# Splitting the fp32 operands of a hidden-layer product into two fp32r parts in a GNN, linear-attention and MoE kernel

## The chip, the cores and the metric

One Trainium2 chip, one core. The metric is the device time of one execution in microseconds (us). The kernel before has a median of 2796.35 us over three runs (2794.38 to 2796.47). The engines are TensorE (PE, its weight loads shown as PEld), VectorE (DVE), ScalarE (ACT), GpSimd (POOL) and SyncE (SP). Each follows its own list of instructions in order and waits on semaphores that the others raise.

## What is computed

A layernorm of 3125 nodes of width 256 feeds two branches, which are added to the input, and a mixture of experts follows.

```python
xn = _layernorm(x, axis=-1)
x = x + _L0_gnn_ref(xn, edge_attr_3, src, dst, ...) + _L0_mix_ref(xn[None], ...)[0]
x = x + _L0_ffn_ref(_layernorm(x, axis=-1)[None], ...)[0]

# graph branch: 100000 edges, gathered by src and summed by dst
m = jnp.concatenate([h[edge_src], w], axis=1)
tmp = jax.nn.relu(m @ W1.T + b1)
h_N = jax.ops.segment_sum(tmp, edge_dst, num_segments=h.shape[0])

# mixer branch, 4 layers
for i in range(DEPTH):
    h = _layernorm(x, ln1_g[i], ln1_b[i])
    x = x + _linear_attn(h, Wq[i], Wk[i], Wv[i], Wo[i], bo[i])
    h = _layernorm(x, ln2_g[i], ln2_b[i])
    x = x + (jax.nn.gelu(h @ W1[i] + b1[i], approximate=False) @ W2[i] + b2[i])
```

The change touches the product `h @ W1[i]`, 256 by 1024, in each of the four layers.

## The kernel before

The 3125 nodes are 25 tiles of 125 rows, in 5 groups of 5 tiles. A layer of the mixer has three parts: `first`, five groups, which sums up keys and values; a middle part, in which the matrix `M_s` is made; and `second`, five groups, which computes the attention's output and the MLP. The last group of a layer (`last=True`) has no next group to prepare.

The graph branch runs inside this as **edge steps**: 500 edges each, 8 of them in a group of `second` (`step(0)` to `step(7)`), 224 in the program. For one edge step:

- POOL issues four indirect DMAs (`group` in `pool_edges`, L423) that gather 125 rows each of `P_d` into `G`, which has room for two steps. The first two of step n+2 wait until the DVE has read the first half of step n's rows, the last two until it has read the second half. Before every eighth it copies the next offsets into `stage` (L414).
- PE makes two products of the edge attributes (`pe_edges`, L362). It then sums the step before (`pe_sums`, L354 and L355, fp32r operands, 256 columns), which waits for `zl` and `onehot` of that step.
- The DVE adds the gathered rows (`z`, L402, one instruction for each half), adds the sums of the step before to `agg` (L382), forms `zl` (L376) and `onehot` (L389).
- ACT forms `zr` (L370) between the two, again by halves. `zr` and `zl` are the fp32r high part and the rest of relu(z).

A group of `second` goes, on PE: five transposes of `qe`, five products with `M_s`, `step(0)`, five transposes of `hn`, then for each of the NF = 8 slices f of the hidden layer two products (tiles 0 to 2 together, 375 columns, and tiles 3 and 4, 250 columns), each over two halves k of the contraction, with `step(1)` to `step(4)` behind f = 0, 2, 4 and 6. Then come the transposes and the query products of the next group, `step(5)`, and the five rows of the second product, with `step(6)` and `step(7)` among them. Results of transposes and of W1 products go through three PSUM banks in turn (`RING`); a bank is free again once ACT has read it, since PE waits on `ring_act`.

ACT turns the transposes of `hn` into features `TT` (L801, scale and shift of the layernorm, two instructions for a tile), and the W1 products into `hid` by Gelu (L892). Its `zr` of step i+1 stands in its list behind the Gelus of f = 2i and ahead of those of f = 2i+1.

The DVE, in its list, has the residual and statistics, the five `hn` (L1512), `step(0)`, `step(1)`, the five `hn` of the next group (L1359), `step(2)` to `step(4)`, the queries (L1456, L1458), `step(5)` and the rest.

The order is written out by hand in each engine's function; there is no planner.

Of the kernel before, what the change touches and what calls it, by code (L numbers as in the profile page):

```python
# [11 lines left out]
def build(nc, x, src, dst, edge_attr, gnn_W1, gnn_b1, gnn_W2,  # L12
# [3 lines left out]
    ALU, ACT, AX = mybir.AluOpType, mybir.ActivationFunctionType, mybir.AxisListType  # L16
# [49 lines left out]
    with ExitStack() as ctx:  # L66
        def sb(name, shape, dt=f32):
            return ctx.enter_context(nc.sbuf_tensor(name, shape, dt))

        def over(name, shape, dt):  # L70


            with nc.sbuf_tensor(name, shape, dt) as tensor:
                return tensor
# [4 lines left out]
        def sem(name):  # L79
            return ctx.enter_context(nc.semaphore(name))  # L80
# [12 lines left out]
        Wq_s, Wk_s, Wv_s, Wo_s = (sb(f"W{n}_s", [128, KD, D]) for n in "qkvo")  # L93


        W1_s = sb("W1_s", [128, KD, FF])
        W2_s = sb("W2_s", [128, NF, D])
        lnp = sb("lnp", [128, L * 8])
# [6 lines left out]
        Wst = sb("Wst", [128, 4 * D], bf16)  # L105

        hn = sb("hn", [T, GT, D])
        es = sb("es", [T, GT, D])
        qe = sb("qe", [T, GT, D])

        inv_tile = over("inv_tile", [T, NT, 2 * MT], bf16)
        PAD = PC[0][1] * T
        TTW = GT * T + 1
        TT = sb("TT", [128, KD, TTW])
        xT_all = over("xT", [128, 2, KD, 128], f32)
        xT_room = sb("xT_room", [128, 2 * KD * 128])
        QT = sb("QT", [128, KD, GT * T])
        V5 = sb("V5", [T, GT, KD, 129])
        eT = sb("eT", [128, KD, GT * T])
        hid = sb("hid", [128, NF, GT * T])  # L120
        M_s = sb("M_s", [128, KD, D])
# [172 lines left out]
        hn_done = sem("hn_done")  # L294
        wA_in, wQ_in, wF_in = sem("wA_in"), sem("wQ_in"), sem("wF_in")

        a_stat, a_aggr, a_mv, a_std, a_rstd = (sem(n) for n in ("a_stat", "a_aggr", "a_mv", "a_std", "a_rstd"))
        b_stat, b_aggr, b_std, b_rstd = (sem(n) for n in ("b_stat", "b_aggr", "b_std", "b_rstd"))
        l_init, k_max, m_new, nb_done, cd_done, m_cp, corr_done = (sem(n) for n in (
# [483 lines left out]
        def _(act):  # L783
# [49 lines left out]
            with act.Fori(0, L) as l:  # L833
# [37 lines left out]
                uM, rM = l * RING_L + (RING_A + RING_M), l * ROW_L + (ROW_A + ROW_M)  # L871
                edges(l * EG_L + (EG_FIRST + EG_M), 0)
                copy_tile(uM, 0, ctxT[:, :, :], 128)
                q_softmax(rM, l * NG)
                edges(l * EG_L + (EG_FIRST + EG_M), 1)

# [98 lines left out]
        def _(pe):  # L975
# [75 lines left out]
            with pe.Fori(0, L) as l:  # L1051
# [65 lines left out]


                pe.wait_ge(wF_in, l * 32 + 32)
                pe.sem_inc(settle_pe, 1)  # L1120

                def second(g, last=False):
# [16 lines left out]
                    for f in range(NF):  # L1139
                        part = slice(128 * f, 128 * f + 128)  # L1140
                        for pc, (a, b) in enumerate(PC):
                            loc = 2 * GT + 2 * f + pc
                            if f == 0:
                                pe.wait_ge(ring_act, u0 + (GT + b + 1))
                            to = slot(u0 + loc, loc)
                            for k in range(KD):
                                ins = pe.matmul(to[:, 0:(b - a) * T], W1_s[:, k, part], TT[:, k, TT_PIECES[pc]],  # L1147
                                                start=k == 0, stop=k == KD - 1)
                            ins.then_inc(ring_full, 1)
                        if f % 2 == 0:  # L1150
                            step(f // 2 + 1)
# [111 lines left out]
        def _(dve):  # L1263
# [127 lines left out]
                dve.wait_ge(a_out[i], len(range(i, AC, AB)) * 48)  # L1391
            dve.wait_ge(xn_out, 16)


            with dve.Fori(0, L) as l:
                dve.wait_ge(a_std, l + 1)
# [75 lines left out]
                                  ALU.mult).then_inc(cn_done, 1)  # L1472
                edges(eM, eM, 0)
                queries(rM, 0, l * NG)
                q_softmax(l * NG)
                dve.wait_ge(rk_done, l + 1)
                for h in range(KD):
# [4 lines left out]
                def second(g, last=False):  # L1482
# [28 lines left out]
                    for j in range(GT):  # L1511
                        dve.tensor_scalar(hn[:, j, :], tile(X, g * GT + j), mv5b[:, j, 0:1], rs5b[:, j:j + 1],  # L1512
                                          ALU.subtract, ALU.mult).then_inc(hn_done, 1)
                    step(0)
                    step(1)
                    if not last:
# [215 lines left out]
```

## Time and profile before

| | |
|---|---|
| median of 3 runs | 2796.35 us |
| profiled execution | 2794.38 us |
| its span in the profile | 2792.6 us |
| PE busy | 2204.5 us, 79% |
| DVE busy | 1592.0 us, 57% |
| POOL busy | 1337.1 us, 48% |
| ACT busy | 1063.5 us, 38% |
| granted TensorE clock, mean | 0.906 of 2.4 GHz |

How to read it: the span is the time between the first and the last instruction of the profiled execution. Busy shares are averages over stages with different limits. In the timeline each row has its start, its length, engine, line, operation, what is written and read, and how many instructions the row merges. In square brackets stands how long the engine had been idle before it and which instruction's semaphore ended that. Fp32 and fp32r both read as f32 on PE.

### The profile page before, as it was taken

The numbers are of one execution on the slowest core, as the hardware profiler recorded it, in microseconds if no ns is written. First come the engines' busy times: TensorE is split into PE (matmuls) and PEld (weight loads), VectorE is DVE, ScalarE is ACT, GpSimd is POOL, SyncE is SP. The second block draws the span as 40 slices with busy tenths as digits, with TensorE's granted clock in tenths as the row PEclk, the third lists the DMA queues.
The fourth block names the chain that finished last, engine by engine and source line by source line (L and its number), as shares of the span: only waits on it lengthen the run. The fifth ranks groups of instructions, "written<-read, shape, count | busy, mean of one in ns | idle before, by whom it ended". The sixth has DMA issues, their size and how long they took to land. (4 is left out here: it accounts for less than half of the span.)

```text
span 2792.6 us, 43955 instructions
## 1 busy us (share of the span) xinstructions
PE 2204.5 (79%) x10622; PEld 1790.6 (64%) x10622; DVE 1592.0 (57%) x3709; ACT 1063.5 (38%) x2363; POOL 1337.1 (48%) x1224
## 2 busy tenths in 40 slices
PE   1348888897888889888988988888897747999940
PEld 1236666676666667666766766666675637999940
DVE  3647766666766666676666667766664561000016
ACT  1235444444444444444444445444442322222210
POOL 3145555565555556655555665655565002221135
PEclk9769999999989999998999999899997868999975
DMA  5522222224222222422222242222223116888843
GB/s 163 163 78 57 68 61 61 61 66 103 58 65 60 61 60 67 105 58 65 61 60 61 68 106 55 62 60 58 60 68 85 65 46 227 251 255 253 254 122 100
DMA packets 257568, 269.38 MB, mean 96 GB/s; under 512 B 145195, under 2 KB 198082, under 8 KB 257406
## 3 DMA queue, kind: packets, MB, share of 16 engines
q0 software_dynamic: 124672, 132.82, 20.1%
q1 hardware_dynamic: 132734, 134.91, 15.1%
q14 instruction: 123, 1.01, 0.1%
q8 instruction: 39, 0.64, 0.1%
HBM read 238.22 MB, written 28.37 MB: 95 GB/s over the span
## 5 line engine op out<-in xcount | busy, mean ns | idle before, releaser
L423 POOL DMA_INDIRECT G<-P_d,stage x896 | 1146.6, 1280 | 861.5 <-DVE z L402 572.2
L370 ACT ACTIVATE zr<-z 125x512 fp32r<-125x512 f32 x448 | 274.9, 638 | 517.1 <-DVE z L402 517.0
L402 DVE TENSOR_TENSOR z<-bank,G 125x512 f32<-125x512 f32 x448 | 292.4, 686 | 298.5 <-PE bank L362 194.5
L1147 PE MATMUL bank<-TT,W_s 128*128 128x250 f32 (+1 forms) x1280 | 381.3, 450 | 5.0 <-ACT TT L801 4.1
L1018 PE MATMUL bank<-W_s,hid 128*125 128x256 f32 x1600 | 359.6, 379 | 0.0
L1147 PEld LDWEIGHTS bank<-TT,W_s 128*128 128x128 f32 x1280 | 248.2, 200 | 112.6 <-issue 17.0
L1018 PEld LDWEIGHTS bank<-W_s,hid 128*125 128x125 f32 x1600 | 292.6, 187 | 42.8
L376 DVE SCALAR_TENSOR_TENSOR zl<-z,zr 125x512 fp32r<-125x512 f32 x448 | 288.1, 684 | 38.4 <-ACT zr L370 37.1
L354 PE MATMUL bank<-zr,onehot 125*125 125x256 f32 x896 | 269.0, 332 | 11.2 <-DVE zl L376 11.2
L1012 PE MATMUL bank<-ident,hn 125*128 125x125 f32 x700 | 140.8, 311 | 166.9 <-DVE hn L1359 77.6
L801 ACT ACTIVATE TT<-bank,lnc 128x125 f32<-128x125 f32 x600 | 214.4, 476 | 42.7 <-PE bank L1012 42.7
L355 PE MATMUL bank<-zl,onehot 125*125 125x256 f32 x896 | 228.1, 285 | 0.0
L1012 PEld LDWEIGHTS bank<-ident,hn 125*128 125x128 f32 x700 | 80.9, 151 | 225.5 <-ACT TT L801 59.1
L892 ACT ACTIVATE hid<-bank,b1c 128x375 f32<-128x375 f32 x320 | 162.7, 519 | 98.1 <-PE bank L1147 97.1
L362 PE MATMUL bank<-Wst,aT 128*125 128x512 bf16 x448 | 142.1, 396 | 72.6 <-DMA aT<-attr_d 56.5
L354 PEld LDWEIGHTS bank<-zr,onehot 125*125 125x125 f32 x896 | 171.6, 192 | 36.3 <-issue 15.3
L1505 DVE TENSOR_TENSOR X<-bank,X 125x256 f32 (+1 forms) x200 | 83.4, 422 | 172.7 <-PE bank L1018 116.3
L355 PEld LDWEIGHTS bank<-zl,onehot 125*125 125x125 f32 x896 | 172.1, 192 | 5.5
L748 POOL DMA_INDIRECT xs<-zn_d,slot_tok x32 | 30.3, 948 | 297.3 <-DVE slot_tok L1677 173.7
L1018 PE MATMUL bank<-M_s,QT 128*125 128x256 f32 x400 | 130.4, 464 | 48.7 <-DVE X L1505 48.7
L955 ACT ACTIVATE QT<-bank,b1e 128x128 f32<-128x128 f32 x256 | 73.0, 369 | 214.2 <-PE bank L1230 214.2
L389 DVE TENSOR_TENSOR onehot<-iota_n,dst_T 125x500 fp32r<-125x500 f32 x224 | 151.0, 674 | 0.0
(284 smaller groups left out, 3368.5 us busy)
## 6 DMA issues: line engine op xcount, KB each, us to landing
W_s<-in_L_ffn_w SPq DMA_DIRECT2D x64, 512.0 KB, 4.5
hid<-in_L_ffn_w SPq DMA_DIRECT2D x64, 512.0 KB, 4.6
G<-P_d,stage POOLq DMA_INDIRECT x896, 4.2
W_s<-in_L_mix_W SPq DMA_DIRECT2D x8, 1024.0 KB
aT<-attr_d SPq DMA_DIRECT2D x224, 31.2 KB
b2e<-in_L_ffn_b SPq DMA_DIRECT2D x32, 128.0 KB, 5.4
eT<-in_L_ffn_b SPq DMA_DIRECT2D x32, 128.0 KB, 5.5
slot_out<-yo SPq DMA_DIRECT2D x32, 128.0 KB, 2.1
```

Source lines behind the costliest of these rows:

```text
L354: nc.tensor.matmul(sum_bank[0:T, 0:D], onehot[:, s, i, :], zr[:, s, i // 2, cols], start=i == 0, stop=False)
L355: ins = nc.tensor.matmul(sum_bank[0:T, 0:D], onehot[:, s, i, :], zl[:, i // 2, cols], start=False, stop=i == ST - 1)
L370: nc.scalar.activation(zr[:, s, k, :], z[:, k, :], ACT.Relu).then_inc(r_done, 1)
L376: nc.vector.scalar_tensor_tensor(zl[:, k, :], z[:, k, :], 0.0, zr[:, s, k, :].bitcast(f32), ALU.max, ALU.subtract).then_inc(lo_done, 1)
L389: nc.vector.tensor_tensor(onehot[:, s, :, :], iota_n[0:ET, :].unsqueeze(1).to_broadcast([ET, ST, T]), dst_T[:, ds(e * ST, ST)].unsqueeze(2 ...
L402: nc.vector.tensor_tensor(z[:, k, :], edge_bank[k][0:ET, :], G[:, ST * s + 2 * k:ST * s + 2 * k + 2, :].rearrange("p j d -> p (j d)"), ALU ...
L423: nc.gpsimd.indirect_dma_start(G[:, j, :], None, P_d[:, :], bass.IndirectOffsetOnAxis(ap=stage[s][:, j:j + 1], axis=0)).then_inc(g_in[j], 16)
L801: ins = act.activation(TT[:, k, tt_cols(j)], RING[loc % 3][:, 128 * k:128 * k + T], ACT.Identity, bias=shift(k), scale=gain(k))
L892: act.activation(hid[:, f, a * T:b * T], RING[loc % 3][:, 0:(b - a) * T], ACT.Gelu, bias=b1c[:, f:f + 1]).then_inc(ring_act, 1)
L1012: ins = pe.transpose(to[:, 128 * k:128 * k + parts], rows[:, 128 * k:128 * k + 128], ident[0:parts, 0:parts])
L1018: ins = pe.matmul(to[0:parts, 0:cols], a, b, start=i == 0, stop=i == len(products) - 1)
L1147: ins = pe.matmul(to[:, 0:(b - a) * T], W1_s[:, k, part], TT[:, k, TT_PIECES[pc]], start=k == 0, stop=k == KD - 1)
```

## The change

The features `TT` and the weights `W1_s` are each split into a high part that is rounded to fp32r and the rest, also as fp32r. The fp32 product over one half k becomes three fp32r products: high by high, rest of `TT` by high of `W1`, high of `TT` by rest of `W1`. The product of the two rests is left out. The first piece has 376 columns in place of 375: the padding column between the two pieces is taken in and is never read.

- In the middle part of each layer ACT writes two high parts of `W1_s` (128 by 1024 each) and the DVE writes the two rests in place of `W1_s`.
- In each group the DVE, between its five `hn` and `step(0)`, makes for each of the five tiles a high part and a rest, once ACT has written the tile's features; the rest stands in place of `TT`.
- PE waits for the rests (`tt_lo`) where it had waited for the features.

The high part `TTh` takes the room that `xT_room` had; the other parts lie over tiles that are idle at that time (`TTl` over `TT`, `W1_l` over `W1_s`, the high parts of `W1_s` over `es` and `eT`).

```diff
@@ ACT, middle part of a layer
+                act.wait_ge(wF_in, l * 32 + 32)
+                act.sem_inc(settle_act, 1)
+                for k in range(KD):
+                    act.activation(W1_h[k][:, :], W1_s[:, k, :], ACT.Copy).then_inc(wF_hi, 1)
                 q_softmax(rM, l * NG)
@@ PE
                 pe.wait_ge(wF_in, l * 32 + 32)
+                pe.wait_ge(wF_lo, l * 2 + 2)
...
                             if f == 0:
-                                pe.wait_ge(ring_act, u0 + (GT + b + 1))
+                                pe.wait_ge(tt_lo, n0 * GT + (b + 2))
                             to = slot(u0 + loc, loc)
+
+                            cols = slice(0, PAD + 1) if pc == 0 else TT_PIECES[1]
                             for k in range(KD):
-                                ins = pe.matmul(to[:, 0:(b - a) * T], W1_s[:, k, part], TT[:, k, TT_PIECES[pc]],
-                                                start=k == 0, stop=k == KD - 1)
+                                for i, (w, t) in enumerate(((W1_h[k][:, part], TTh), (W1_h[k][:, part], TTl), (W1_l[:, k, part], TTh))):
+                                    ins = pe.matmul(to[:, 0:cols.stop - cols.start], w, t[:, k, cols],
+                                                    start=k == 0 and i == 0, stop=k == KD - 1 and i == 2)
@@ DVE
+            def rest(of, low, high):
+                return dve.tensor_tensor(low, of, high.bitcast(f32), ALU.subtract)
...
                 queries(rM, 0, l * NG)
+                for k in range(KD):
+                    dve.wait_ge(wF_hi, l * 2 + k + 1)
+                    rest(W1_s[:, k, :], W1_l[:, k, :], W1_h[k][:, :]).then_inc(wF_lo, 1)
                 q_softmax(l * NG)
...
+                    for j in range(GT):
+                        cols = tt_cols(j)
+                        dve.wait_ge(ring_act, u0 + GT + j + 2)
+                        dve.tensor_copy(TTh[:, :, cols], TT[:, :, cols]).then_inc(tt_hi, 1)
+                        dve.wait_ge(tt_hi, n0 + j + 1)
+                        rest(TT[:, :, cols], TTl[:, :, cols], TTh[:, :, cols]).then_inc(tt_lo, 1)
                     step(0)
                     step(1)
```

On the DVE, at the head of a group of `second`, the five `hn` stood directly ahead of `step(0)`, whose first work is `z`:

```order
L1512 TENSOR_SCALAR hn<-X,mv5b,rs5b 125x256 x5
L385 ISA
L385 REGISTER_ALU
L385 TENSOR_LOAD blk_row
L385 ISA x2
L397 ISA
L399 REGISTER_ALU
L401 ISA
L402 TENSOR_TENSOR z<-bank,G 125x512 x2
```

In the changed kernel five pairs of a cast and a subtraction stand in between, each pair behind a wait for one tile's features:

```order
L1534 TENSOR_SCALAR hn<-X,mv5b,rs5b 125x256 x5
L1538 ISA
L1539 CAST TTh<-TT 128x2x125
L1412 TENSOR_TENSOR TTl<-TT,TTh 128x2x125
L1538 REGISTER_ALU
...
L1539 CAST TTh<-TT 128x2x125
L1412 TENSOR_TENSOR TTl<-TT,TTh 128x2x125
L391 ISA
L391 REGISTER_ALU
```

`z` of `step(0)`, the first instruction of the DVE's edge step, moved behind ten new instructions.

On PE, the products of f = 0 before; each row's "x2" is the two halves k:

```order
L1144 REGISTER_ALU
L1147 MATMUL bank<-TT,W_s 128x375 x2
L1144 REGISTER_ALU
L1002 REGISTER_ALU
L1147 MATMUL bank<-TT,W_s 128x250 x2
L361 ISA
```

And in the changed kernel:

```order
L1155 ISA
L1012 REGISTER_ALU
L1161 MATMUL bank<-TTh,W_h 128x376
L1161 MATMUL bank<-TTl,W_h 128x376
L1161 MATMUL bank<-TTh,W_l 128x376
L1161 MATMUL bank<-TTh,W_h 128x376
L1161 MATMUL bank<-TTl,W_h 128x376
L1161 MATMUL bank<-TTh,W_l 128x376
L1155 REGISTER_ALU
L1012 REGISTER_ALU
L1161 MATMUL bank<-TTh,W_h 128x250
```

Four fp32 products became twelve fp32r products in each f, in the same place, with the same edge steps between them.

## Rows read from the trace of the kernel before

**Rows 1.** The page's first part: busy us (share of the span) xinstructions.
```profile
PE 2204.5 (79%) x10622; PEld 1790.6 (64%) x10622; DVE 1592.0 (57%) x3709; ACT 1063.5 (38%) x2363; POOL 1337.1 (48%) x1224
```

**Rows 2.** Costliest groups: line, engine, out<-in, xcount | busy, mean ns | idle before, releaser.
```profile
L1147 PE MATMUL bank<-TT,W_s 128*128 128x250 f32 (+1 forms) x1280 | 381.3, 450 | 5.0 <-ACT TT L801 4.1
```

**Rows 3.** Timeline of PE in one group: start us, us, engine, line, xcount [idle before].
```profile
1105.23 4.37 PE L1147 MATMUL bank<-TT,W_s 128*128 128x375 f32 x16
1109.44 0.59 PE L362 MATMUL bank<-Wst,aT 128*125 128x512 bf16 x2
...
1110.11 0.28 PE L354 MATMUL bank<-zr,onehot 125*125 125x256 f32 x1
1110.23 0.28 PE L355 MATMUL bank<-zl,onehot 125*125 125x256 f32 x1
...
1110.82 4.37 PE L1147 MATMUL bank<-TT,W_s 128*128 128x375 f32 x16
```

**Rows 4.** Timeline of PE: ten fp32 transposes of 125 columns, and what follows them.
```profile
1087.93 1.55 PE L1012 MATMUL bank<-ident,qe 125*128 125x125 f32 x10
1089.32 1.03 PE L1018 MATMUL bank<-M_s,QT 128*125 128x256 f32 x4
```

**Rows 5.** Timeline of all engines in a group of `second`, from hn to features.
```profile
1031.08 1.71 DVE L1512 TENSOR_SCALAR hn<-X,mv5b,rs5b 125x256 f32 x5
1032.03 3.58 ACT L801 ACTIVATE TT<-bank,lnc 128x125 f32<-128x125 f32 x10 [1.20 <-PE bank L1012]
1032.70 1.28 DVE L402 TENSOR_TENSOR z<-bank,G 125x512 f32<-125x512 f32 x2
1034.33 1.22 POOL L423 DMA_INDIRECT G<-P_d,stage  x1 [18.62 <-DVE z L402]
1034.36 2.48 PE L1147 MATMUL bank<-TT,W_s 128*128 128x375 f32 x8 [0.35 <-ACT TT L801]
...
1052.82 1.21 POOL L423 DMA_INDIRECT G<-P_d,stage  x1 [0.31 <-issue]
...
1057.04 0.69 DVE L402 TENSOR_TENSOR z<-bank,G 125x512 f32<-125x512 f32 x1 [2.30 <-DMA G<-P_d,stage]
...
1058.30 0.92 ACT L892 ACTIVATE hid<-bank,b1c 128x375 f32<-128x375 f32 x2
...
1058.91 0.79 PE L1012 MATMUL bank<-ident,hn 125*128 125x125 f32 x4 [1.59 <-ACT hid L892]
1059.10 3.58 ACT L801 ACTIVATE TT<-bank,lnc 128x125 f32<-128x125 f32 x10
```

**Rows 6.** The same timeline in other groups: first and last z of such a stretch.
```profile
397.85 1.28 DVE L402 TENSOR_TENSOR z<-bank,G 125x512 f32<-125x512 f32 x2
...
422.27 0.69 DVE L402 TENSOR_TENSOR z<-bank,G 125x512 f32<-125x512 f32 x1 [2.40 <-DMA G<-P_d,stage]
...
1373.97 1.28 DVE L402 TENSOR_TENSOR z<-bank,G 125x512 f32<-125x512 f32 x2
...
1398.63 0.69 DVE L402 TENSOR_TENSOR z<-bank,G 125x512 f32<-125x512 f32 x1 [0.66 <-DMA G<-P_d,stage]
```

**Rows 7.** The last group of a layer: its second z of step 5.
```profile
1129.65 0.69 DVE L402 TENSOR_TENSOR z<-bank,G 125x512 f32<-125x512 f32 x1 [2.92 <-DMA G<-P_d,stage]
```

**Rows 8.** Groups of DVE instructions, shapes apart: xcount | busy us, mean ns.
```profile
L382 DVE TENSOR_TENSOR agg<-bank,agg 125x256 f32 x224 | 93.2, 416 | 3.9 <-PE bank L355 3.9
L1458 DVE TENSOR_TENSOR qe<-bank,qm 125x256 f32<-125x256 f32 x100 | 42.4, 424 | 3.4
L1466 DVE TENSOR_TENSOR qe<-qe,qr 125x1280 f32<-125x1280 f32 x20 | 29.8, 1492 | 0.7
L1348 DVE COPY mvA<-mv 125x10 f32 x26 | 4.5, 175 | 6.3 <-DVE mv L1333 6.3
L1556 DVE COPY V<-agg 125x1280 f32 x3 | 2.5, 817 | 0.0
```

**Rows 9.** Timeline of the middle part of a layer, around the softmax of the queries.
```profile
793.26 1.27 ACT L870 ACTIVATE qe<-qe 125x1280 f32<-125x1280 f32 x1 [8.55 <-DVE qe L1458]
...
794.56 1.49 DVE L1462 TENSOR_REDUCE qs<-qe 125x40 f32<-125x1280 f32 x1 [1.42 <-ACT qe L870]
...
798.20 0.85 PE L1012 MATMUL bank<-ident,qe 125*128 125x125 f32 x6 [2.94 <-DVE qe L1466]
```

**Rows 10.** Two stretches: us, busy us (x) of PE, PEld, DVE, ACT, POOL, granted clock, DMA.
```profile
1018.00:1031.00 13.00, 7.44 (x25) 5.63 (x25) 4.62 (x16) 0.30 (x1) 0.00 (x0) 0.74 0.02 5
1066.00:1088.00 22.00, 22.00 (x117) 19.16 (x116) 16.92 (x30) 6.24 (x8) 15.74 (x13) 1.00 0.31 76
```

**Rows 11.** Timeline of PE at 1022 us, inside the first of these stretches.
```profile
1022.24 2.07 PE L1018 MATMUL bank<-M_s,QT 128*125 128x256 f32 x4 [4.53 <-DVE X L1505]
```

More of the change, by code:

```diff
@@ L93, in build @@
         Wq_s, Wk_s, Wv_s, Wo_s = (sb(f"W{n}_s", [128, KD, D]) for n in "qkvo")
+        W1_l = over("W1_l", [128, KD, FF], f32r)
         W1_s = sb("W1_s", [128, KD, FF])
@@ L107, in build @@
         hn = sb("hn", [T, GT, D])
+        W1_h1 = over("W1_h1", [128, FF], f32r)
         es = sb("es", [T, GT, D])
@@ L113, in build @@
         TTW = GT * T + 1
+        TTl = over("TTl", [128, KD, TTW], f32r)
         TT = sb("TT", [128, KD, TTW])
         xT_all = over("xT", [128, 2, KD, 128], f32)
-        xT_room = sb("xT_room", [128, 2 * KD * 128])
+        TTh = sb("TTh", [128, KD, TTW], f32r)
         QT = sb("QT", [128, KD, GT * T])
         V5 = sb("V5", [T, GT, KD, 129])
+        W1_h0 = over("W1_h0", [128, FF], f32r)
+        W1_h = [W1_h0, W1_h1]
         eT = sb("eT", [128, KD, GT * T])
@@ L295, in build @@
         wA_in, wQ_in, wF_in = sem("wA_in"), sem("wQ_in"), sem("wF_in")
+        tt_hi, tt_lo, wF_hi, wF_lo = (sem(n) for n in ("tt_hi", "tt_lo", "wF_hi", "wF_lo"))
         a_stat, a_aggr, a_mv, a_std, a_rstd = (sem(n) for n in ("a_stat", "a_aggr", "a_mv", "a_std", "a_rstd"))
@@ L1392, in _ @@
             dve.wait_ge(xn_out, 16)
+            for part in (TTh, TTl):
+                dve.tensor_copy(part[:, :, PAD:PAD + 1], ident[:, 0:KD].unsqueeze(2)).then_inc(tt_lo, 1)
+            def rest(of, low, high):
+                return dve.tensor_tensor(low, of, high.bitcast(f32), ALU.subtract)
             with dve.Fori(0, L) as l:
```

## The prediction, written before the changed kernel ran

> **What bounds the kernel now.** The page's first part comes first: PE is busy for 79% of the span, DVE 57%, POOL 48% [rows 1]. That looks like a kernel that gains whatever its matmuls lose. Then the costliest groups: the W1 product stands there with 1280 instructions and 381.3 us [rows 2]. There are only 4 x 5 x 8 x 2 x 2 = 640 fp32 products (layers, groups, slices, pieces, halves), so each is two instructions. Then the timeline of one group. On PE alone it seems settled: between two edge steps 16 instructions of L1147, that is 8 fp32 products, take 1109.44 - 1105.23 = 4.21 us with no idle time [rows 3].
>
> With all engines side by side it isn't settled. In the group at 1032 us the DVE starts `z` of step 0 at 1032.70. POOL had been idle for 18.62 us waiting for exactly that, and issues its first gather at 1034.33. From there its issues follow one another with no wait that matters; the twelfth, which carries the second half of step 4, starts at 1052.82. Its data lands 4.2 us later, and at 1057.04 the DVE starts the second `z` of step 4 after an idle 2.30 us that a DMA ended. ACT can't go past its `zr`, so the Gelu of f = 7 starts at 1058.30; PE, idle for 1.59 us, gets its bank from that Gelu; the features of the next group start at 1059.10 [rows 5]. So the stretch from the first `z` to these features is a chain over POOL and the DMA: 1057.04 - 1032.70 = 24.34 us, and 2.06 us more to the features. In other groups the first piece is 422.27 - 397.85 = 24.42 and 1398.63 - 1373.97 = 24.66 us, ended by a DMA each time [rows 6]. PE looks busy beside this chain, because its own products happen to take nearly as long. After the features PE sets the pace to the end of the group: from 1066 to 1088 us it is busy for 22.00 of 22.00 us [rows 10].
>
> **What PE saves.** Per slice f, four fp32 products take 4.21 / 2 = 2.105 us. An fp32r product of 256 columns follows the one before in 1110.23 - 1110.11 = 0.12 us [rows 3], or 0.47 ns a column. Twelve of them of mean (376 + 250) / 2 = 313 columns are then at most 12 x 313 x 0.47 = 1.77 us. A narrower fp32r product isn't in this trace; ten fp32 transposes of 125 columns are followed by the next work after 1089.32 - 1087.93 = 1.39 us, so even with half the columns such an instruction takes 0.14 us [rows 4], and 250 columns can't be much under 0.12. Columns alone, at the fp32 rate of a quarter, 2.105 / 4 x 12 / 4 = 1.58 us, are the other end. PE saves 0.34 to 0.53 us a slice; I take 0.4, or 3.2 us a group.
>
> The Trainium skill says that true fp32 makes four passes through the array (FP8 and Floating Point Precision, TensorE Precision Notes). By that alone three passes in place of four save a quarter of the product, 0.53 us a slice and 84 us over 160 slices; this is the faster rival's best case, below. The rows bear the four passes out (2.105 us for 1250 columns at 2.4 GHz is 4.04 cycles a column), but not that the end of the stretch hangs on them.
>
> **What the DVE pays, and when.** The new pairs stand ahead of `z` of step 0. Features come from ACT at 3.58 / 5 = 0.716 us a tile, so tile 0 is ready at 1032.75 and tile 4 at 1035.61 [rows 5]. A subtraction of 250 elements is near `agg`, 0.42 us. A copy of 10 elements within SBUF takes 0.175 and of 1280 elements 0.817 us, so one of 250 takes 0.175 + 240 x 0.51 ns = 0.30 us if the cast to fp32r goes at that rate, else 0.42 like L1458 [rows 8].
> - Lower end, the pairs keep up with ACT: after 1035.61 a semaphore (0.06), the cast 0.30, a step between dependent instructions 0.05, and 0.34 from the start of the subtraction to that of the next instruction (1.71 / 5, as `hn` does it [rows 5]): `z` starts at 1036.36 in place of 1032.70, 3.66 us later.
> - Upper end, each pair takes 0.87 us (0.42 + 0.05 + 0.40) from 1032.82 on: `z` starts at 1037.17, 4.47 us later.
>
> I take 4.0 us, nearer the cast in its quick form. The Trainium skill gives fp32 copies within SBUF twice the rate of two-tensor operations (VectorE: DVE Perf Modes, The perf-mode tier table); that is the lower end. If the cast to fp32r doesn't have it, the upper end is due.
>
> **What hangs on it.** POOL's first gather moves by the same 4.0 us, and with it the twelfth and the landing: the second `z` of step 4 moves to about 1061.0, the features to 1063.1. What could hide it? Not the idle time at the landing, since it is the DVE that waits there for the data, not the data for the DVE. Is PE done by then? Its first piece now waits for the rest of tile 2 (about 1035.5, not 1034.36), the second for tile 4 (about 1036.4). Its sums of step 0 need `zl`, which follows `z` after some 3 us as before (about 1040), a stall of about 2 us between f = 0 and f = 1. Six slices at 1.7 and three edge steps at 1.38 us (1110.82 - 1109.44 [rows 3]) are 14.3 us more, f = 7 and the edge step ahead of it 3.1, small waits for `z` and `zl` of steps 2 and 3 some 2: f = 7 ends at about 1059.5 to 1060, ahead of the 1062.3 at which its Gelu can run. So PE's saving is spent in waits, and POOL's chain decides. Does POOL wait again on the way? Its ninth gather, about 1052, needs the first `z` of step 2, which comes near 1048: no.
>
> **The sum.**
> - 16 groups with a next group: the features move by 4.0 us and PE's part behind them has no slack: 64 us.
> - 4 last groups: no queries follow; the sums of step 4 and the second half of step 5 are awaited directly, and the latter is ended by a DMA too, after 2.92 us idle [rows 7]. Again 4.0 each: 16 us.
> - Middle part: the two high parts on ACT fall in its idle 8.55 us. The two rests on the DVE are 1024 elements each, about 1.2 us by L1466's 1.49 us for 1280 [rows 8], 2.4 us in front of L1462. There the DVE had been idle for 1.42 us, and behind it PE waits 2.94 us for the result [rows 9]: 1.0 us a layer, 4 us. Below 0 it can't be; without cover it would be 2.4 a layer.
> - Clock: PE idles more. Where it idled before, from 1018 to 1031 us, the granted clock is 0.74 of full speed, and four instructions take 2.07 us [rows 10, 11] where 1.03 is usual [rows 4]. Such a stretch costs a group 0 to 1.6 us; I take it for 3 of 20 groups, 5 us. Upper end 32.
> - In the prologue two tiny casts: nothing.
>
> Sum 64 + 16 + 4 + 5 = 89 us on the profiled execution's 2794.38, or 2883.4; that execution was 2 us under the median of the runs, so 2885.4. The forecast's own bounds: 20 x 3.66 = 73, less 20 us if POOL's issues, some of which take 1.4 to 1.8 us beside the DVE's work and 1.2 otherwise, get quieter: 2796 + 53 = 2849. Above: 20 x 4.47 + 10 + 32 = 131, or 2928.
>
> **The rivals.**
> - *Faster, PE sets the pace.* If the DMA wait at step 4 has slack that the trace hides, so that gathers 9 to 12 could land over 4 us sooner against `z` of step 0, a group becomes shorter by PE's 3.2 us less the 1.1 us by which f = 0 starts later: 2.1 x 20 = 42, less 4 in the middle, gives 2758; with the four-passes figure 84 - 22 - 4 = 58, or 2738. Against it: 24.3 to 24.7 us in all groups that I read, with a DMA as releaser, while PE's own part there varied. It decides only if the second `z` of step 4 isn't awaited from a DMA. Chance 6 in 100.
> - *No change.* The same with the saving spent on the stall behind f = 0: within 0.2% of 2796. Chance 2.
> - *Much slower, the change doesn't give PE its cheap products.* No fp32r product under 256 columns is in the trace. If those of 250 columns run at the fp32 rate (0.42 us each), a slice costs 6 x 0.42 + 6 x 0.177 = 3.6 us, PE ends f = 7 at 1070, and the features start 11.3 us late instead of 4.0: 20 x 11.3 + 9 = 235, or 3031. It decides from about 0.25 us a product. For it: nothing but the absence of a row; against it, the transposes of 125 columns at 0.14 us. Chance 10.
> - *The forecast*, POOL's chain moved by the pairs: 82.
>
> **How the numbers follow.** Forecast 2885. Of its 82, nearly all lies within 2845 and 2950 (its bounds, the upper one widened since clock and stalls add up only one way); the faster, the same and the much slower case are left out with 18 in 100. What can be told from no change here is about 0.2%, or 5.6 us. Faster 0.06, same 0.02, slower 0.92.
>
> **What would show it.** In the timeline of the changed kernel: the cast and the subtraction at 0.28 to 0.42 and 0.42 us, the last pair ending 0.7 to 1.5 us after the last feature; `z` of step 0 starting 3.7 to 4.5 us later against `hn`; POOL idle 4 us longer ahead of its first gather; the second `z` of step 4 again 24.4 us after the first and ended by a DMA; L1161 under 1.8 us a slice; PE idle ahead of the sums behind f = 0 and for 2 to 4 us behind f = 7; group periods of 76 us in place of 72. It is wrong if `z` to `z` shrinks below 22 us, if a product of 250 columns takes over 0.25 us, or if PE shows no idle time between f = 7 and the transposes.

## The result, and the profile after

The changed kernel takes 2897.06 us (median of 4 runs, 2888.73 to 2902.8) against 2796.41 us for the kernel before beside it: a ratio of 1.0358, 95% interval 1.0336 to 1.0381, or 100.7 us more. The profiled execution took 2899.83 us, its span is 2898.1 us. The forecast was 2885, with 2845 to 2950 as its range.

The page of the changed kernel: its first part (busy us, share of the span, instructions), then rows of the costliest groups (busy us, mean ns of one, idle time before them and what ended most of it).

```profile
PE 2201.0 (76%) x11262; PEld 1875.4 (65%) x11262; DVE 1670.3 (58%) x3919; ACT 1058.9 (37%) x2371; POOL 1349.5 (47%) x1224
...
L408 DVE TENSOR_TENSOR z<-bank,G 125x512 f32<-125x512 f32 x448 | 295.9, 687 | 365.0 <-DMA G<-P_d,stage 196.1
...
L1161 PE MATMUL bank<-TTh,W_h 128*128 128x250 f32 (+1 forms) x640 | 219.4, 343 | 82.8 <-ACT hid L902 57.1
```

PE's busy time is all but the same, 2204.5 us before [rows 1] and 2201.0 now, in a span that is 105 us longer; the DVE has 78 us more. The W1 product had 5.0 us of idle time ahead of its instructions [rows 2]; the first of its three products alone has 82.8 now. Ahead of `z` the DVE waits 196.1 us for gathers.

The same group as in [rows 5], the fourth of five in its layer, in the timeline of the changed kernel: start us, us, engine, line, operation, count [idle time before, and what ended it].

```profile
1069.76 1.71 DVE L1534 TENSOR_SCALAR hn<-X,mv5b,rs5b 125x256 f32 x5
1070.69 3.57 ACT L807 ACTIVATE TT<-bank,lnc 128x125 f32<-128x125 f32 x10 [1.20 <-PE bank L1022]
1071.53 0.29 DVE L1539 CAST TTh<-TT 128x250 fp32r<-128x250 f32 x1
1071.86 0.42 DVE L1412 TENSOR_TENSOR TTl<-TT,TTh 128x250 fp32r<-128x250 f32 x1
...
1074.27 0.52 PE L1161 MATMUL bank<-TTl,W_h 128*128 128x376 f32 x1
1074.58 0.52 PE L1161 MATMUL bank<-TTh,W_l 128*128 128x376 f32 x1
...
1074.63 0.42 DVE L1412 TENSOR_TENSOR TTl<-TT,TTh 128x250 fp32r<-128x250 f32 x1
...
1075.95 1.29 DVE L408 TENSOR_TENSOR z<-bank,G 125x512 f32<-125x512 f32 x2 [0.91 <-issue]
...
1077.49 1.28 DVE L382 SCALAR_TENSOR_TENSOR zl<-z,zr 125x512 fp32r<-125x512 f32 x2
1077.59 1.68 POOL L429 DMA_INDIRECT G<-P_d,stage  x1 [20.45 <-DVE z L408]
...
1078.32 0.35 PE L360 MATMUL bank<-zr,onehot 125*125 125x256 f32 x1 [0.59 <-DVE zl L382]
...
1079.41 0.33 PE L1161 MATMUL bank<-TTh,W_h 128*128 128x376 f32 x1
1079.58 0.33 PE L1161 MATMUL bank<-TTl,W_h 128*128 128x376 f32 x1
...
1080.43 0.28 PE L1161 MATMUL bank<-TTh,W_h 128*128 128x250 f32 x1
1080.55 0.28 PE L1161 MATMUL bank<-TTl,W_h 128*128 128x250 f32 x1
...
1099.41 0.28 PE L1161 MATMUL bank<-TTh,W_l 128*128 128x250 f32 x1
1099.53 0.38 PE L1022 MATMUL bank<-ident,hn 125*128 125x125 f32 x2
1100.78 0.69 DVE L408 TENSOR_TENSOR z<-bank,G 125x512 f32<-125x512 f32 x1 [2.83 <-issue]
...
1102.65 0.79 PE L1022 MATMUL bank<-ident,hn 125*128 125x125 f32 x4 [2.74 <-ACT hid L902]
1102.85 3.57 ACT L807 ACTIVATE TT<-bank,lnc 128x125 f32<-128x125 f32 x10
```

Read down the DVE rows: the last pair ends at 1075.05, then nothing for 0.91 us, then `z`. From `hn` to `z` are 1075.95 - 1069.76 = 6.19 us, where [rows 5] have 1.62. POOL's first gather starts 1.64 us behind `z`, as before, and the features of the next group start 1102.85 - 1075.95 = 26.90 us behind it (1059.10 - 1032.70 = 26.40 before). PE ends f = 7 at 1099.5 and idles 2.74 us: it isn't what the group waits for. The idle time ahead of the second `z` of step 4 is put down to "issue" in this group and to a gather's DMA in the 19 others.

From the timelines of both kernels, the stretches of all 20 groups added up, in us:

| stretch | before | after | difference |
|---|---|---|---|
| `hn` to `z` of step 0 | 32.40 | 123.20 | +90.8 |
| `z` to POOL's first gather | 32.35 | 32.50 | +0.1 |
| first to twelfth gather | 370.42 | 379.75 | +9.3 |
| twelfth gather to second `z` of step 4 | 90.17 | 90.75 | +0.6 |
| that `z` to the next group's `hn`, 16 groups | 715.84 | 713.40 | -2.4 |
| the same behind the last groups of the first 3 layers (edge steps, next layer's first and middle part) | 531.05 | 536.00 | +4.9 |
| ahead of the first group (with the first layer's middle part), and behind that `z` of the last | 1020.38 | 1022.46 | +2.1 |

Nine tenths of the loss stand in one row, the stretch in which the pairs are. The last two rows hold the middle parts of the layers, three and one of them:

```profile
818.42 2.35 DVE L1412 TENSOR_TENSOR W_l<-W_s,W_h 128x1024 fp32r<-128x1024 f32 x2
...
818.62 1.27 ACT L876 ACTIVATE qe<-qe 125x1280 f32<-125x1280 f32 x1 [6.67 <-DVE qe L1477]
820.69 1.48 DVE L1481 TENSOR_REDUCE qs<-qe 125x40 f32<-125x1280 f32 x1
```

The reduction started 0.03 us after ACT's `qe` had ended [rows 9]; now, behind the two rests of W1, 820.69 - 819.89 = 0.80 us after, and so in each of the four layers.

### The profile page after: what moved, and what is told of

The parts are those of the page before. It is cut to its first block and busy times, and to the rows that moved or that the text cites. A ratio compares the mean times of both kernels' runs of the same rounds, so it can differ in the third digit from the quotient of the medians.

```text
span 2898.1 us, 45573 instructions
## 1 busy us (share of the span) xinstructions
PE 2201.0 (76%) x11262; PEld 1875.4 (65%) x11262; DVE 1670.3 (58%) x3919; ACT 1058.9 (37%) x2371; POOL 1349.5 (47%) x1224
## 3 DMA queue, kind: packets, MB, share of 16 engines
q14 instruction: 126, 1.03, 0.1%
## 5 line engine op out<-in xcount | busy, mean ns | idle before, releaser
L429 POOL DMA_INDIRECT G<-P_d,stage x896 | 1164.5, 1300 | 953.0 <-DVE z L408 679.5
L408 DVE TENSOR_TENSOR z<-bank,G 125x512 f32<-125x512 f32 x448 | 295.9, 687 | 365.0 <-DMA G<-P_d,stage 196.1
L360 PE MATMUL bank<-zr,onehot 125*125 125x256 f32 x896 | 278.6, 341 | 18.1 <-DVE zl L382 17.0
L1161 PE MATMUL bank<-TTh,W_h 128*128 128x250 f32 (+1 forms) x640 | 219.4, 343 | 82.8 <-ACT hid L902 57.1
L361 PE MATMUL bank<-zl,onehot 125*125 125x256 f32 x896 | 238.1, 294 | 0.0
L360 PEld LDWEIGHTS bank<-zr,onehot 125*125 125x125 f32 x896 | 179.4, 200 | 50.4 <-issue 33.3
L1161 PE MATMUL bank<-TTl,W_h 128*128 128x250 f32 (+1 forms) x640 | 211.1, 330 | 0.0
L1161 PE MATMUL bank<-TTh,W_l 128*128 128x250 f32 (+1 forms) x640 | 210.4, 329 | 0.0
L1161 PEld LDWEIGHTS bank<-TTh,W_h 128*128 128x128 f32 x640 | 133.8, 209 | 99.4 <-ACT hid L902 67.7
L361 PEld LDWEIGHTS bank<-zl,onehot 125*125 125x125 f32 x896 | 180.5, 201 | 5.2
L902 ACT ACTIVATE hid<-bank,b1c 128x375 f32<-128x375 f32 x320 | 151.7, 516 | 23.4 <-PE bank L1161 11.6
```

Of the source, the lines that this page charges most:

```text
L360: nc.tensor.matmul(sum_bank[0:T, 0:D], onehot[:, s, i, :], zr[:, s, i // 2, cols], start=i == 0, stop=False)
L361: ins = nc.tensor.matmul(sum_bank[0:T, 0:D], onehot[:, s, i, :], zl[:, i // 2, cols], start=False, stop=i == ST - 1)
L408: nc.vector.tensor_tensor(z[:, k, :], edge_bank[k][0:ET, :], G[:, ST * s + 2 * k:ST * s + 2 * k + 2, :].rearrange("p j d -> p (j d)"), ALU ...
L429: nc.gpsimd.indirect_dma_start(G[:, j, :], None, P_d[:, :], bass.IndirectOffsetOnAxis(ap=stage[s][:, j:j + 1], axis=0)).then_inc(g_in[j], 16)
L902: act.activation(hid[:, f, a * T:b * T], RING[loc % 3][:, 0:(b - a) * T], ACT.Gelu, bias=b1c[:, f:f + 1]).then_inc(ring_act, 1)
L1161: ins = pe.matmul(to[:, 0:cols.stop - cols.start], w, t[:, k, cols], start=k == 0 and i == 0, stop=k == KD - 1 and i == 2)
```

## The experiments

The theory to be tested: what sets the time is the chain from `z` of step 0 over POOL's gathers to the next features, the pairs are paid in full because they stand ahead of it, and PE's saving is worth nothing beside it. The rival: PE's own work sets the pace to a good part, so what PE saves or loses shows. All ratios are against the kernel before, run beside.

### Each half alone

**The pairs alone**, PE with its fp32 products of before:

```
- for i, (w, t) in enumerate(((W1_h[k][:, part], TTh), (W1_h[k][:, part], TTl), (W1_l[:, k, part], TTh))):
-     ins = pe.matmul(to[:, 0:cols.stop - cols.start], w, t[:, k, cols], ...)
+ ins = pe.matmul(to[:, 0:(b - a) * T], W1_s[:, k, part], TT[:, k, TT_PIECES[pc]],
+                 start=k == 0, stop=k == KD - 1)
```

> The changed kernel with PE's W1 products put back as they were: fp32, two instructions each, from TT and W1_s. The DVE still makes the five casts and five subtractions ahead of z of step 0, and ACT and the DVE still split W1 (the rests are written over the high parts, so that TT and W1_s stay whole). The computation is the reference's. If the delay of POOL's chain is the cause (POOL theory), PE's saving was spent in waits and this kernel takes as long as the changed one: 2897 us, up to 15 us more where the slower products come within reach of the chain. If PE sets the pace (PE rival), the change had a saving of 3.2 us a group that is now gone: 2897 + 64 = 2961 us.

Measured: 2895.17 us (2894.25 to 2898.21), ratio 1.0347 (1.0330 to 1.0365). That is the changed kernel's time within 2 us, without any of its saving on PE. PE's product has 403.6 us of busy time in place of 219.4 + 211.1 + 210.4 (busy times of pipelined products overlap, so these don't compare), and nothing is lost by it. The rival's 2961 fell. The query products take 96.8 us over 16 groups here, 95.4 in the changed kernel and 83.8 before: what they lose to a lower clock in the changed kernel needs no saving on PE, it comes with the delay too.

**PE's part alone**, twelve products of the high parts, no pairs; the rests are left out, so it computes something else:

```
- for i, (w, t) in enumerate(((W1_h[k][:, part], TTh), (W1_h[k][:, part], TTl), (W1_l[:, k, part], TTh))):
+ for i, (w, t) in enumerate(((W1_h[k][:, part], TTh), (W1_h[k][:, part], TTh), (W1_h[k][:, part], TTh))):
- for j in range(GT):   # the five pairs, and the rests of W1
-     ...
```

> The changed kernel without any work of the DVE for the split: ACT writes the features straight into TTh as fp32r, and PE makes its twelve fp32r products for a slice, all three from the high parts. The rests of TT and of W1 are left out, so it computes the high product three times over. POOL theory: z of step 0 is back at 1.62 us behind hn, the chain over POOL is as before, and PE's saving has nowhere to go: 2794 us, between 2785 and 2800. PE rival: 20 x 3.2 us less than before, 2732 us.

Measured: 2826.77 us (2824.61 to 2827.64), ratio 1.0098 (1.0081 to 1.0115). Both theories missed, and on the same side: with less to do on PE and nothing added on the DVE the kernel is 30 us slower than before. The chain is as it was: `hn` to `z` 32.41 us over the 20 groups, first to twelfth gather 368.88, and f = 0 to f = 7 on PE take 430.74 us in place of 480.06, 2.5 us less a group. The loss is behind the second `z` of step 4, 741.21 in place of 715.84 us. PE there, in this kernel:

```profile
423.31 0.38 PE L1022 MATMUL bank<-ident,hn 125*128 125x125 f32 x2
426.63 2.42 PE L1022 MATMUL bank<-ident,hn 125*128 125x125 f32 x8 [2.95 <-ACT hid L902]
428.85 6.72 PE L1028 MATMUL bank<-Wq_s,TT 128*125 128x256 f32 x20
...
422.00:432.00 10.00, 7.04 (x29) 5.33 (x28) 4.35 (x8) 5.55 (x14) 7.67 (x7) 0.69 0.31 78
```

The last row is the view by stretches, with the columns of [rows 10]: the granted clock from 422 to 432 us is 0.69, so for a good part of it TensorE has its lower level, 1.2 GHz, after an idle time of 2.95 us. The twenty query products take 6.72 us. The same stretch of the kernel before has an idle time of 1.66 us and a clock of 1.00:

```profile
424.14 0.79 PE L1012 MATMUL bank<-ident,hn 125*128 125x125 f32 x4 [1.66 <-ACT hid L892]
...
426.15 5.24 PE L1018 MATMUL bank<-Wq_s,TT 128*125 128x256 f32 x20
...
422.00:432.00 10.00, 7.60 (x37) 5.17 (x36) 6.71 (x15) 4.91 (x13) 7.37 (x8) 1.00 0.30 75
```

There the query products take 5.24 us in each of 16 groups. This is the stretch where PE sets the pace, so it is paid in full: over the 16 groups they take 104.1 in place of 83.8 us.

**The same with four products** where it has three, 16 a slice: more work for PE.

```
- ..., (W1_h[k][:, part], TTh), (W1_h[k][:, part], TTh))):
+ ..., (W1_h[k][:, part], TTh), (W1_h[k][:, part], TTh), (W1_h[k][:, part], TTh))):
```

> As the kernel with twelve fp32r products a slice from unsplit operands, but with sixteen (the high product four times over, all gathers made), so that PE works for some 4.6 us more in a group. That kernel was 28 us slower than the one before, with POOL's chain as before; in its trace the granted clock falls to half around the features of the next group, and the query products take 5.8 to 7.0 us instead of 5.24. Clock theory: the fall comes from PE's idle time ahead of the features; with more work there the clock stays up, and the kernel gets faster by more work: 2797 us, between 2790 and 2805. If the extra time has another cause, it stays at 2827 us or gets longer.

Measured: 2813.26 us (2809.74 to 2817.64), ratio 1.0060 (1.0040 to 1.0079). A third more work on the W1 product makes the kernel 13.5 us faster. The direction is that of the clock, the size half of what was expected: here the f = 7 products reach to the transposes with no idle time, and the second `z` of step 4 comes 0.4 us a group later instead (99.73 against 92.53 us from the twelfth gather).

**The same with the twelve products of f = 7 done twice**, in the idle time only:

```
+ for again in range(2 if f == NF - 1 else 1):
      for k in range(KD):
          ...
```

> The kernel with PE's twelve fp32r products alone (2827 us in its own run; it leaves out the rests, each product being of high parts), in which the twelve products of the last slice, f = 7, are done twice: the second set overwrites the bank with the same sums before the Gelu is released. PE has 12 products more a group, about 1.75 us, in a place where it was idle for 2.5 to 3 us ahead of the transposes of the next group's features. Theory of the clock: the 25 us that this kernel lost in the stretches behind the features come from PE's idle time ahead of them; with the idle time mostly filled the query products take 5.24 us again in place of 5.8 to 7.05, and the time falls by 12 to 27 us, to 2800 to 2815. Rival: the clock falls for another reason, or the extra products only add: 2827 to 2833.

Measured: 2805.26 us (2800.97 to 2807.55, 9 runs), ratio 1.0025 (1.0013 to 1.0038), 21.5 us less than without the repetition. PE at the same place:

```profile
423.40 0.38 PE L1022 MATMUL bank<-ident,hn 125*128 125x125 f32 x2
425.08 0.79 PE L1022 MATMUL bank<-ident,hn 125*128 125x125 f32 x4 [1.30 <-ACT hid L902]
...
427.09 5.24 PE L1028 MATMUL bank<-Wq_s,TT 128*125 128x256 f32 x20
...
422.00:432.00 10.00, 7.96 (x43) 5.79 (x42) 6.16 (x13) 4.92 (x13) 7.37 (x8) 1.00 0.29 75
```

The idle time is 1.30 us, the granted clock 1.00, the query products 5.24 us. Over 16 groups they take 91.7 us (in 7 groups they still take 6.1 to 6.6), and the stretch behind the second `z` of step 4 sums to 723.74 us. So the idle time that the saving leaves on PE costs clock where PE's speed counts: that is shown, since filling it gives the clock back. The Trainium skill tells of the same, a clock that falls after PE has been idle and is earned back by work (TensorE: Matmul & The Clock Gate, Part 1: The HAM clock gate); the trace agrees, with 0.69 against 1.00. The length of this one idle time doesn't decide it alone: in the kernel before, 1.84 us in one group were followed by query products of 5.24 us, and here 1.54 us in another by 6.54.

### Where the pairs stand

**The block number read ahead of the pairs.** The 0.91 us between the last pair and `z` are idle with no releaser but "issue". There the DVE's queue reads the number of the edge block from memory (`block_of` in `dve_edges`); before, that stood hidden behind the five `hn`, now the queue comes to it only after the last pair's wait.

```
+ ahead = block_of(eg(0) * PG - 1)
  pairs()
- step(0)
+ dve_edges(eg(0) * PG, eg(0) * PG, eg(0), 0, reg=ahead)
```

> The changed kernel, full computation, with the DVE's load of the block number for step 0 ahead of the five pairs instead of behind them. In the changed kernel the DVE is idle for 0.91 us between the last subtraction and z of step 0, with nothing shown that ended it; if that is the latency of this load, no longer covered by queued hn instructions, z of step 0 comes at 5.28 us behind the first hn instead of 6.20, and the kernel takes 2897 - 20 x 0.9 = 2879 us. If it is the semaphore between ACT's features and the DVE or anything else in the pairs, it stays at 2897 us.

Measured: 2892.17 us (2885.88 to 2896.72), ratio 1.0332 (1.0309 to 1.0356). In its timeline:

```profile
402.62 1.71 DVE L1536 TENSOR_SCALAR hn<-X,mv5b,rs5b 125x256 f32 x5
...
407.16 0.29 DVE L1542 CAST TTh<-TT 128x250 fp32r<-128x250 f32 x1
407.88 1.29 DVE L408 TENSOR_TENSOR z<-bank,G 125x512 f32<-125x512 f32 x2
```

`z` follows the last pair directly, 5.26 us behind `hn` (105.18 us over 20 groups, 18.0 less). The mechanism is as said; the time fell by only 4.9 us, since the stretch behind the second `z` of step 4 grew from 713.40 to 721.92 us and the last groups and the rest took a little more. The query products, with 99.1 us in place of 95.4, are part of that; what else stood in that stretch stays open. The intervals of this kernel and the changed one overlap.

**The pairs behind `z` of step 0**, the whole computation:

```
- for j in range(GT):            # pairs, then step(0)
-     ...
- step(0)
+ dve_edges(eg(0) * PG, eg(0) * PG, eg(0), 0, between=pairs)   # z, then pairs
```

> The changed kernel, full computation, with the five pairs moved behind the two z of step 0 on the DVE. POOL theory: z of step 0 again 1.62 us behind the first hn; z of step 1 then becomes the next to be late, since the sums, zl and onehot stand behind the pairs: about 1.2 us against before at POOL's fifth gather. 2796 + 20 x (1.2 + 0.5) + 5 = 2835 us. If the DVE's 3.6 us of work for the split cost its time wherever they stand, it stays at about 2897 less the 0.9 us of idle time per group, 2879 us.

Measured: 2826.65 us (2825.2 to 2832.77), ratio 1.0106 (1.0085 to 1.0126): 70 us of the 100 are back, by the order of the DVE's instructions alone.

```profile
469.84 1.71 DVE L1536 TENSOR_SCALAR hn<-X,mv5b,rs5b 125x256 f32 x5
471.46 1.28 DVE L408 TENSOR_TENSOR z<-bank,G 125x512 f32<-125x512 f32 x2
...
473.08 1.40 POOL L431 DMA_INDIRECT G<-P_d,stage  x1 [14.16 <-DVE z L408]
473.31 0.28 DVE L1542 CAST TTh<-TT 128x250 fp32r<-128x250 f32 x1
...
473.96 0.61 DVE L1542 CAST TTh<-TT 128x250 fp32r<-128x250 f32 x1
...
479.14 1.29 DVE L408 TENSOR_TENSOR z<-bank,G 125x512 f32<-125x512 f32 x2 [0.36 <-PE bank L368]
480.75 1.21 POOL L431 DMA_INDIRECT G<-P_d,stage  x1 [1.48 <-DVE z L408]
```

`z` is again 1.62 us behind `hn`. The pairs now push `zl` and with it step 1: its `z` starts 7.68 us behind that of step 0 (5.30 before: 1038.00 against [rows 5]'s 1032.70), and POOL's fifth gather waits 1.48 us for it. From the first to the twelfth gather it is 406.49 us over 20 groups, 36 more than before. Behind `z` of step 0 POOL still feels the pairs; other places, or another engine, weren't tried.

**The same with the products of f = 7 done twice**, edit as above:

> The kernel with the pairs behind z of step 0 (2827 us in its own run, the whole computation), in which the twelve products of f = 7 are done twice, to the same result. Its query products took 6.1 us against 5.24 before the change, 14 us over 16 groups, but the later stretch of low clock, about 37 us behind the features, is missing there in 11 of 16 groups. Theory of the clock, simple form: the query products go back to 5.24 us and the time falls by about 10 us, to 2813 to 2820. Rival: the low stretch only moves back to 37 us behind the features, where the W2 rows pay for it, and the time stays at 2825 to 2832.

Measured: 2820.92 us (2816.77 to 2825.26), ratio 1.0084 (1.0061 to 1.0107), 5.7 us less than without, between the two expectations. The query products are back at 5.24 us in all 16 groups (6.1 without the repetition), but low stretches some 35 us behind the features, under the next group's products with `M_s`, came back: 9 groups have one, 4 without the repetition.

**The changed kernel with the products of f = 7 done twice**:

> The changed kernel with the twelve products of f = 7 done twice, to the same result. There PE is idle for 2.74 us between the first transposes of the next group's features and the rest, and the query products take 5.98 to 6.33 us in most groups. Theory of the clock, simple form: 5 to 15 us faster than the changed kernel, 2882 to 2892. Rival, the low stretch only moves: 2894 to 2900. POOL's chain isn't touched: z of step 0 still starts 6.2 us behind hn.

Measured: 2898.58 us (2883.67 to 2901.8, 5 runs), ratio 1.0365 (1.0345 to 1.0386). One execution took 2883.67 us, four took 2897.7 to 2901.8: by the median no gain. The profile is of the first of these; it shows query products of 5.24 us in 14 of 16 groups and can't say where the time of the other four went. That stays open.

### The chain made lighter

If POOL's chain bounds the group, a group with three gathers a step in place of four must change what each half of the change is worth. The fourth is left out in three kernels.

```
- for j in (ST * s + 2 * k, ST * s + 2 * k + 1):
+ for j in (ST * s + 2 * k, ST * s + 2 * k + 1)[:2 - k]:
```

**The kernel before:**

> The kernel before with three gathers for an edge step in place of four: the fourth of each step is left out, and its 125 rows of G stay as they were set to zero at the start, so the graph branch's sums lack them. From the first z of step 0 to the second of step 4 POOL now issues 9 gathers and not 12, some 4.6 us less. POOL theory: PE takes over at once, since it was only 0 to 1.6 us behind the chain; 2780 us, between 2765 and 2792. PE rival: no gain, 2796 us.

**The changed kernel:**

> The changed kernel with three gathers for an edge step in place of four (the fourth of each left out, its rows zero). The DVE's pairs still delay z of step 0 by 4.6 us. POOL theory: the chain is 4.6 us shorter, so the delay is covered, and PE ends f = 7 about 26 us behind the first hn as in the kernel before; the kernel takes 2790 us, between 2780 and 2805, within some 10 to 20 us of the kernel before with three gathers. If the pairs cost their time on the DVE whatever POOL does, it stays 95 to 100 us above that kernel: 2880 us.

**PE's part alone:**

> Twelve fp32r products for a slice from unsplit operands (the high product three times, no rests) and three gathers for an edge step. With the chain out of the way PE's saving of 3.2 us a group must show: POOL theory 2780 - 50 = 2730 us, between 2715 and 2750. If PE's saving has no effect for another reason (the clock or ACT takes it back), it stays at 2780 us or above.

Measured: 2758.83 (2757.55 to 2762.62), ratio 0.9865; 2768.71 (2765.78 to 2773.72), ratio 0.9904; and 2694.07 us (2690.23 to 2699.99), ratio 0.9632. Together:

| | four gathers | three gathers |
|---|---|---|
| kernel before | 2796.41 | 2758.83 |
| changed kernel | 2897.06 | 2768.71 |
| PE's part alone | 2826.77 | 2694.07 |
| what the change costs | +100.7 | +9.9 |
| what PE's part alone is worth | +30.4 | -64.8 |

What ends the idle time ahead of `z` changes with it. The group of `z` on the page of the kernel before, with three gathers:

```profile
L402 DVE TENSOR_TENSOR z<-bank,G 125x512 f32<-125x512 f32 x448 | 289.3, 686 | 240.1 <-PE bank L362 209.1
```

With four a DMA ended 83.8 of 298.5 us of this; here PE ended 209.1 of 240.1. Now f = 0 to f = 7 are the path, 484.49 us over the 20 groups with fp32 products and 421.27 with PE's part alone: 63.2 us less, or 3.16 a group. That is PE's saving, with 0.4 us a slice as the prediction took it. That the whole kernel is faster by nearly the same, 64.8 us (63.4 by the spans), is in part luck: from `z` to `z` 51.6 us are gone, from there to the features 4.4, and 12.3 lie between the features and the next `hn`, where 8 groups have a later stretch of low clock and 12 had one; the remaining stretches took 4.9 us more. In the changed kernel `z` of step 0 is as late as with four gathers (123.24 us behind `hn` in all), but from there to the second `z` of step 4 it takes 20.3 us a group where the kernel before takes 23.8: a path over PE doesn't begin at that `z`. The spans of the two profiled executions differ by 6.4 us: 90.9 more for the pairs, 70.3 less between the two `z`, 19.8 less in the 16 stretches behind them and 5.6 more elsewhere. All three were 21 to 36 us faster than expected, and below the ranges given; in the kernel before, 17 us of the 35 by which its span is shorter lie between the first `z` and the second `z` of step 4 (23.8 us a group in place of 24.65), 9 in the stretches behind the last groups, 5 ahead of the first group and 4 behind the last.

## Why the prediction came out as it did

**What bounds.** Right. `z` to `z` is 25.15 us on average, 24.63 to 25.43 (before 24.65, 24.33 to 24.96), the features follow 2.07 us later in both, and with POOL's chain lighter the change costs a tenth. The rival by which PE sets the pace fell with the pairs alone (2895, not 2961) and with PE's part alone, which lost 30 us. The prediction showed 24.3 to 24.7 us in three groups; over all 20 it was up to 24.96.

**PE's saving.** 0.4 us a slice was taken, 0.395 measured where it shows. fp32r products of 250 columns follow one another in 0.12 us (1080.55 - 1080.43), those of 376 in 0.17: the much slower rival, 250 columns at the fp32 rate, fell.

**The term of the pairs was mis-sized.** The prediction took 4.0 us a group, 80 in all; it is 4.54, or 90.8 in all, above the upper end of 4.47. The pairs themselves kept up with ACT and came out exactly at the lower end: the cast 0.292 us, the subtraction 0.420, one pair for each 0.69 us of ACT's features. The sum left out what stands between the last pair and `z` in the queue: the read of the block number, 0.91 us, cost nothing while five `hn` covered it. 3.66 + 0.91 = 4.57 us. Of the Trainium skill's rule for fp32 copies the prediction said that it gives the lower end: for the cast it holds (0.292 against 0.420 us), and the upper end's price had another cause than a slow cast.

**From `z` to `z` nothing was to change; it grew by 0.5 us a group.** 9.3 of these 10.1 us are between POOL's first and twelfth gather. The first itself takes 1.68 to 1.70 us in place of 1.22, in each of the 20 groups, which is 20 x 0.46 = 9.2 us. The others moved both ways and cancel: from its start to the next, the third takes 0.27 and the eleventh 0.14 us longer on average, the fourth, fifth and sixth 0.13, 0.20 and 0.10 less. Ahead of the change ACT's `zr` was held up by its features, and the DVE's `zl` began 1.82 us behind the gather; now ACT is free when `z` comes, `zl` starts at 1077.49 and the gather at 1077.59, side by side, and so in all 20 groups. That the one slows the other is read from the trace and wasn't tried by itself. The prediction let POOL's issues get quieter (20 us at most) and not louder.

**The stalls behind f = 0** were put at about 2 us; in the group shown PE waits 0.59 us for `zl`. Its own f = 0 filled the rest, at the lower clock (1074.58 - 1074.27 = 0.31 us from product to product of 376 columns, against 0.17 in f = 1). f = 7 ends 23.6 us behind `z` (1099.53 against 1075.95), where 22.8 to 23.3 had been forecast, and PE idles 2.74 us (2 to 4).

**The middle part** was put at 1.0 us a layer and is 0.80 - 0.03 = 0.77, 3.1 us in all.

**The clock** was put at 5 us from 3 groups. It costs in 12: there the query products take 5.95 to 6.55 us in place of 5.24, 11.6 us over the 16 groups. Yet the stretch from the features to the next `hn` is 2.3 us shorter over these groups, since two things went the other way. The later low stretches, some 36 us behind the features, lie under the next group's products with `M_s`. 12 groups had one before; 4 of these are gone, while others are longer, and from there to `hn` it is 5.2 us less in all. And at the end of its loop over the groups, where it jumps back, the DVE stands idle for a shorter time, and PE waits for the `X` behind it. The DVE's `X` and PE's next products with `M_s`, before and in the changed kernel:

```profile
459.84 0.76 DVE L1505 TENSOR_TENSOR X<-bank,X 125x256 f32 x2 [4.23 <-issue]
...
461.39 1.86 PE L1018 MATMUL bank<-M_s,QT 128*125 128x256 f32 x4
...
470.02 0.76 DVE L1527 TENSOR_TENSOR X<-bank,X 125x256 f32 x2 [3.17 <-issue]
...
471.58 1.03 PE L1028 MATMUL bank<-M_s,QT 128*125 128x256 f32 x4
```

Four instructions with `M_s` take 1.86 us in a low stretch and 1.03 without one. Over the 12 jumps PE's wait falls from 48.7 to 37.5 us. Why the jump is shorter stays open, and nothing of it was foreseen: that the clock and the rest came out near the forecast is luck.

The sum was 89 us: 80 + 4 + 5. The spans differ by 105.5: 90.8 for the pairs, 10.1 between the two `z`, 3.1 in the middle part, and 1.5 for the rest, the clock among it. Of the 16.5 us by which the sum was short, 10.8 are the pairs' and 10.1 the second `z`'s, less 0.9 in the middle part and 3.5 in the clock and the rest.

**What didn't follow from any step**: PE's part alone as a loss of 30 us. The prediction's faster rival and its terms had PE's saving at nothing or as a gain; that idle time on PE lowers the clock in the next stage stood only in the 5 us of the clock. None of the kernels that compute the whole result and have PE's cheap products came back to the time of before; the best, the two with `z` first, are 0.8 and 1.1% slower.

## What to carry to other kernels

Ask for each instruction that is put into an engine's queue which engine waits for the one behind it; ahead of the instruction that starts a chain over POOL and the DMA it is paid in full, and what had been hidden in that queue (here the read of a block number) is paid with it. Work taken from an engine that doesn't set the pace in one stage can still cost in the next: idle time on TensorE ahead of a stage that it bounds lowered its clock there. Filling that idle time with products that nobody needs made the kernel with PE's part alone 21 us faster; in the two kernels that compute the whole result it gave 6 us and nothing, as low stretches came back elsewhere or for a reason that stays open. Whether a saving is real can be tested by making the supposed bound lighter and looking whether the saving appears.

## What the runs showed of the hardware

- The granted clock from 422 to 432 us was 1.00 after an idle time of PE of 1.66 us, 1.00 after 1.30 and 0.69 after 2.95 us; twenty products of 256 columns then took 5.24, 5.24 and 6.72 us. In the changed kernel with three gathers idle times of 0.95 to 1.92 us ahead of them were followed by 5.24 us in 7 groups and 6.1 to 6.6 in 9.
- A cast of 128 x 250 elements to fp32r takes 0.29 us. In the kernel with the pairs behind `z`, 80 casts ran beside POOL's issue of a gather: the 40 that began about 0.2 us into it took 0.28 us, like the one at 473.31, and the 40 that began about 0.8 us into it took 0.6 us and ended 0.09 us behind it. The issue took 1.31 to 1.42 us in place of 1.22, and the subtractions stayed at 0.42. By the Trainium skill a DVE operation in a quicker mode and GpSimd take turns on one pair of ports, each for a whole instruction (SBUF — State Buffer, SBUF: two separate sides). The later casts agree with such a wait, but the earlier ones were done inside the issue's time, so it isn't the whole of what the profile shows as the issue that holds them up.
- A gather's issue on POOL takes 1.22 us alone and 1.68 us where a `zl` of 125 x 512 elements starts 0.1 us ahead of it.
- A read of a number from memory in the DVE's queue costs 0.91 us when no instruction covers it.
- Where the DVE jumps back at the end of its loop over the groups it was idle for 4.23 us in the kernel before and 3.17 us in the changed one, in the rows shown.
